# Matrix 0 of a batched product: transposes and roundings of its first row tile cut into blocks, new order on VectorE

### Which function is being tuned?

```python
def reference(x, itok, T):              # x: (16, 512, 512), itok: (16,), T: (100, 512, 512), all float32 but itok
    Tb = T[itok - 1]
    return x + jnp.einsum('bij,bjk->bik', Tb, x)
```

### What was edited?

Matrix 0's row tiles are taken in the order 3, 2, 1, 0 of the four rows that lie in one partition, so that the block of the first row tile that holds the diagonal is the last of its four blocks. Those four blocks are transposed into four PSUM banks, each transpose announced by itself; the first three need only the load, the last one the added diagonal. ScalarE rounds them in three pieces (1, 2 and 1 blocks), VectorE takes their rest in two (3 and 1), and x's rest for matrix 0 in four pieces in place of two. The products of the first row tile are issued in the order in which these pieces come. The idle matmuls become 13, all ahead of the first transpose, on a tile of zeros that VectorE fills; three on the identity behind the first transposes go away. On VectorE the four transposes of matrix 1 are spread among the lo parts of matrices 0 and 1, where before they stood ahead of most of them. ScalarE's order around matrix 1 is changed likewise. GpSimd no longer waits for VectorE's diagonal before it adds its own. Transfers and their sizes stay the same; the first turn of SyncE's loop is written out. The buffers of PSUM are declared as two tensors of four banks in place of eight of one. In the matrices behind the first, in row tile 0, both lo·hi pairs now come before the hi·lo products.

```diff
-    WARM_UP, KEEP_WARM = 9, 3
+    WARM_UP = 13
...
+        idle_operand = sb("idle_operand", [P, P], F32)
...
+        def Tt0_ps(r):
+            if r == 0:
+                return acc_ps[1][:, :, 0:P]
+            bank = acc_ps[0][:, C - 1] if r == 1 else acc_ps[1][:, r - 1]
+            return bank.rearrange("p (c m) -> p c m", c=C)
...
+        def diagonal_of_T0(r):
+            return T0_rows[:, r, C - 1 - r::C]
...
                                         pattern=[[-1, P * BLK // D], [0, D // BLK]],
                                         channel_multiplier=1).then_inc(mask_built, 1)
 
-            pool.wait_ge(T0_ready, 1)
             for r in range(1, C):
                 pool.wait_ge(T0_loaded[r], MOVED)
-                own = T0_rows[:, r, r::C]
-                nc.gpsimd.tensor_tensor(own, own, identity[:], ALU.add).then_inc(T0_ready, 1)
+                own = diagonal_of_T0(r)
+                nc.gpsimd.tensor_tensor(own, own, identity[:], ALU.add).then_inc(T0_rest_ready, 1)
             pool.wait_ge(mask_built, G + 1)
 
             def add_identity(s, loads):
...
             load_T(picked(1), 1)
             load_x(1, 1)
             reload(2, 0, used_before=False)
-            with sp.Fori(0, RELOAD_TURNS) as turn:
+            reload(3, 1)
+            store(0, 0)
+            reload(4, 0)
+            store(1, 1)
+            with sp.Fori(1, RELOAD_TURNS) as turn:
                 for s in range(SLOTS):
                     b = turn * SLOTS + s
...
                                 product(s, r, c, Tt_lo, x_hi)
+                        for half in range(HALVES):
                             pe.wait_ge(x_lo_ready, b * HALVES + half + 1)
-                            for c in cs:
+                            for c in range(half * HC, (half + 1) * HC):
                                 last = product(s, r, c, Tt_hi, x_lo, last=(c == C - 1))
                     else:
                         for c in range(C):
...
                         last = half_product(bank, c, Tt_lo, x_hi, cols, last=(c == C - 1))
                     last.then_inc(multiplied, 1)
 
+            def transpose_first_block(c):
+                nc.tensor.transpose(Tt0_ps(0)[:, c], T0_rows[:, 0, columns(c)], identity[:]).then_inc(T0_transposed, 1)
+
             def transpose_T0(r):
 
-                pe.wait_ge(T0_ready, r + 1)
+                pe.wait_ge(T0_rest_ready, r)
                 for c in range(C):
-                    last = nc.tensor.transpose(Tt0_ps[r][:, c], T0_rows[:, r, c::C], identity[:])
+                    last = nc.tensor.transpose(Tt0_ps(r)[:, c], T0_rows[:, r, columns(c)], identity[:])
                 last.then_inc(T0_transposed, 1)
 
             def first_stage():
 
+                pe.wait_ge(T0_loaded[0], MOVED)
+                for c in range(C - 1):
+                    transpose_first_block(c)
+                pe.wait_ge(T0_ready, 1)
+                transpose_first_block(C - 1)
+
+                pe.wait_ge(x_hi_ready, 1)
+                pe.wait_ge(Tt0_hi_parts_ready, 1)
+                product(0, 0, 0, Tt_hi, x_hi, first=True)
+                pe.wait_ge(Tt0_hi_parts_ready, 2)
+                product(0, 0, 1, Tt_hi, x_hi)
+                pe.wait_ge(x0_right_hi_ready, 1)
+                product(0, 0, 2, Tt_hi, x_hi)
+                pe.wait_ge(x0_lo_0_ready, 1)
+                product(0, 0, 0, Tt_hi, x_lo)
                 pe.wait_ge(Tt_hi_ready, 1)
-                for half, ready in enumerate((x_hi_ready, x0_right_hi_ready)):
-                    pe.wait_ge(ready, 1)
-                    for c in range(half * HC, (half + 1) * HC):
-                        product(0, 0, c, Tt_hi, x_hi, first=(c == 0))
+                product(0, 0, 3, Tt_hi, x_hi)
+                pe.wait_ge(x_lo_ready, 1)
+                product(0, 0, 1, Tt_hi, x_lo)
+                pe.wait_ge(Tt0_lo_part_ready, 1)
+                for c in range(C - 1):
+                    product(0, 0, c, Tt_lo, x_hi)
+                pe.wait_ge(Tt_lo_ready, 1)
+                product(0, 0, 3, Tt_lo, x_hi)
                 transpose_T0(1)
-                pe.wait_ge(Tt_lo_ready, 1)
-                for c in range(C):
-                    product(0, 0, c, Tt_lo, x_hi)
-                for half in range(HALVES):
-                    pe.wait_ge(x_lo_ready, half + 1)
-                    for c in range(half * HC, (half + 1) * HC):
-                        last = product(0, 0, c, Tt_hi, x_lo, last=(c == C - 1))
-                last.then_inc(multiplied, 1)
+                pe.wait_ge(x0_lo_2_ready, 1)
+                product(0, 0, 2, Tt_hi, x_lo)
+                pe.wait_ge(x_lo_ready, HALVES)
+                product(0, 0, 3, Tt_hi, x_lo, last=True).then_inc(multiplied, 1)
                 for r in range(1, C):
                     pe.wait_ge(Tt_hi_ready, r + 1)
+                    if r == C - 1:
+
+                        pe.wait_ge(Tt_lo_ready, 2)
                     for c in range(C):
                         product(0, r, c, Tt_hi, x_hi, first=(c == 0))
                         product(0, r, c, Tt_hi, x_lo)
...
-
-
+                    nc.tensor.matmul(acc_ps[1][:, C - 1, 0:P], idle_operand[:], idle_operand[:], start=True, stop=True)
+
+
+
+            pe.wait_ge(idle_zeroed, 1)
+            warm_up(WARM_UP)
             pe.wait_ge(identity_ready, 1)
-            warm_up(WARM_UP)
-
-
-            transpose_T0(0)
-            warm_up(KEEP_WARM)
+
+
             first_stage()
             stage(1, 1)
             with pe.Fori(1, TURNS) as turn:
...
-                act.wait_ge(T0_transposed, r + 1)
-                nc.scalar.copy(Tt_hi[0][:, r], Tt0_ps[r]).then_inc(Tt_hi_ready, 1)
+                act.wait_ge(T0_transposed, C + r)
+                nc.scalar.copy(Tt_hi[0][:, r], Tt0_ps(r)).then_inc(Tt_hi_ready, 1)
...
             nc.scalar.dma_start(x_sb[0][:], x_rows[0]).then_inc(x_loaded[0], 16)
             act.wait_ge(x_loaded[0], MOVED)
             round_x(0, 0)
-            round_T0(0)
+            act.wait_ge(T0_transposed, 1)
+            nc.scalar.copy(Tt_hi[0][:, 0, 0], Tt0_ps(0)[:, 0]).then_inc(Tt0_hi_parts_ready, 1)
+            act.wait_ge(T0_transposed, 3)
+            nc.scalar.copy(Tt_hi[0][:, 0, 1:3], Tt0_ps(0)[:, 1:3]).then_inc(Tt0_hi_parts_ready, 1)
+            act.wait_ge(T0_transposed, 4)
+            nc.scalar.copy(Tt_hi[0][:, 0, 3], Tt0_ps(0)[:, 3]).then_inc(Tt_hi_ready, 1)
             round_T0(1)
-            take(0, 0, 0)
+            take_first(0)
             round_T0(2)
-            take(0, 0, 1)
+            take_first(1)
+            round_T0(3)
+            take_first(2)
+            round_T(1, 1, 0)
             act.wait_ge(x_loaded[1], MOVED)
             round_x(1, 0)
-            round_T0(3)
             round_x(1, 1)
-            round_T(1, 1, 0)
-            take(0, 0, 2)
+            take_first(3)
             round_T(1, 1, 1)
             round_T(1, 1, 2)
-            take(0, 0, 3)
             round_T(1, 1, 3)
             stage(1, 1, 2, None)
...
                         rest_of_x(b, s, r - 1)
                 rest_of_T(b, s, C - 1)
 
+            def rest_of_x0(c):
+                return nc.vector.tensor_tensor(x_lo[0][:, c], x_sb[0][:, c], x_hi[0][:, c].bitcast(F32), ALU.subtract)
+
+            def rest_of_first_T(cs):
+                return nc.vector.tensor_tensor(Tt_lo[0][:, 0, cs], Tt0_ps(0)[:, cs], Tt_hi[0][:, 0, cs].bitcast(F32),
+                                               ALU.subtract)
+
+            nc.vector.memset(idle_operand[:], 0.0).then_inc(idle_zeroed, 1)
             dve.wait_ge(x_loaded[0], MOVED)
             nc.vector.tensor_copy(x_hi[0][:, halves(1)], x_sb[0][:, halves(1)]).then_inc(x0_right_hi_ready, 1)
             dve.wait_ge(identity_ready, 1)
             dve.wait_ge(T0_loaded[0], MOVED)
-            own = T0_rows[:, 0, 0::C]
+            own = diagonal_of_T0(0)
             nc.vector.tensor_tensor(own, own, identity[:], ALU.add).then_inc(T0_ready, 1)
-            rest_of_x(None, 0, 0)
-            rest_of_T(0, 0, 0, from_sb=False)
-            rest_of_x(None, 0, 1)
+            dve.wait_ge(x_hi_ready, 1)
+            rest_of_x0(0).then_inc(x0_lo_0_ready, 1)
+            rest_of_x0(1).then_inc(x_lo_ready, 1)
+            dve.wait_ge(Tt0_hi_parts_ready, 2)
+            rest_of_first_T(slice(0, 3)).then_inc(Tt0_lo_part_ready, 1)
+            dve.wait_ge(Tt_hi_ready, 1)
+            rest_of_first_T(slice(3, 4)).then_inc(Tt_lo_ready, 1)
+            dve.wait_ge(x0_right_hi_ready, 1)
+            rest_of_x0(2).then_inc(x0_lo_2_ready, 1)
+            rest_of_x0(3).then_inc(x_lo_ready, 1)
             rest_of_T(0, 0, 1, from_sb=False)
+            rest_of_T(0, 0, 2, from_sb=False)
 
             dve.wait_ge(T_ready, 1)
             transpose(1, 0)
+            rest_of_T(0, 0, 3, from_sb=False)
             transpose(1, 1)
-            rest_of_T(0, 0, 2, from_sb=False)
-            transpose(1, 2)
-            transpose(1, 3)
-            rest_of_T(0, 0, 3, from_sb=False)
```

(50 more changed lines are left out.)

### What does the profiler show before the change?

One profiled execution on the slowest core, in us unless ns is written; L12 is line 12 of the kernel. 1 busy time (PEld: TensorE's weight loads), 2 busy tenths in 40 slices (PEclk: granted clock), 3 DMA queues, 4 the chain that ended last, 5 costly groups with the idle time before them and its releaser, 6 DMA issues.

```text
span 187.8 us, 2712 instructions
## 1 busy us (share of the span) xinstructions
PE 181.6 (97%) x820; PEld 151.1 (80%) x820; DVE 140.3 (75%) x158; ACT 101.1 (54%) x161; POOL 13.7 (7%) x29
## 2 busy tenths in 40 slices
PE   6699999999999999999999999999999999999993
PEld 6587888888888888888888888888888888888883
DVE  0738989799776977879598787989797987879000
ACT  2326935582835538384463838475565728474221
POOL 4401010101000010100101010100201010100000
PEclk9999999999999999999999999999999999999999
DMA  5999989999999999999999999999999999750623
GB/s 211 313 233 392 184 277 235 398 206 396 218 346 260 263 341 191 381 216 293 308 241 371 214 356 244 335 288 318 318 274 351 223 388 211 266 227 0 246 89 112
DMA packets 37447, 50.40 MB, mean 268 GB/s; under 512 B 1602, under 2 KB 32578, under 8 KB 33474
## 3 DMA queue, kind: packets, MB, share of 16 engines
q1 hardware_dynamic: 37154, 49.16, 95.5%
q10 hardware_dynamic: 288, 1.18, 1.7%
HBM read 33.55 MB, written 16.78 MB: 268 GB/s over the span
## 4 chain that ended last, share of the span: by engine, by line
PE 89%; DMA 4%; SPq 3%; DVE 1%; issue 1%; POOL 0%; ACT 0%
PE acc_ps L240 88%; DMA T_sb<-in_L_cond_T_dram 3%; PE acc_ps L268 2%; SPq L186 1%; SPq L211 1%; DVE Tt_sb L409 1%; DMA itok_sb<-in_itok_B_dram 1%; SPq L177 1%; DVE Tt_lo L427 0%; POOL T_sb L166 0%; ACT y_sb L400 0%
## 5 line engine op out<-in xcount | busy, mean ns | idle before, releaser
L240 PE MATMUL acc_ps<-x_hi,Tt_hi 128*128 128x512 f32 x252 | 92.8, 390 | 0.0
L240 PE MATMUL acc_ps<-x_lo,Tt_hi 128*128 128x512 f32 x252 | 92.7, 389 | 0.0
L409 DVE STREAM_TRANSPOSE Tt_sb<-T_sb 128x512 f32<-128x512 f32 x60 | 65.1, 1112 | 10.0 <-POOL T_sb L166 10.0
L240 PE MATMUL acc_ps<-x_hi,Tt_lo 128*128 128x512 f32 x252 | 70.1, 390 | 0.3 <-DVE Tt_lo L427 0.3
L240 PEld LDWEIGHTS acc_ps<-x_hi,Tt_hi 128*128 128x128 f32 x252 | 47.2, 188 | 10.2 <-ACT Tt_hi L347 0.6
L240 PEld LDWEIGHTS acc_ps<-x_hi,Tt_lo 128*128 128x128 f32 x252 | 47.1, 188 | 10.1 <-DVE Tt_lo L427 0.5
L240 PEld LDWEIGHTS acc_ps<-x_lo,Tt_hi 128*128 128x128 f32 x252 | 47.3, 188 | 9.8
L427 DVE TENSOR_TENSOR Tt_lo<-Tt_sb,Tt_hi 128x512 fp32r<-128x512 f32 x60 | 41.5, 694 | 17.6 <-ACT Tt_hi L352 15.6
L352 ACT CAST Tt_hi<-Tt_sb 128x512 fp32r<-128x512 f32 x60 | 37.1, 620 | 31.2 <-DVE Tt_sb L409 31.2
L342 ACT CAST x_hi<-x_sb 128x1024 fp32r<-128x1024 f32 x31 | 32.6, 1052 | 35.1 <-DMA out_dram<-y_sb 30.6
L357 ACT COPY y_sb<-acc_ps 128x512 f32<-128x512 f32 x63 | 36.7, 583 | 10.5 <-PE acc_ps L240 10.3
(11 more groups left out here) (17 smaller groups left out, 12.3 us busy)
## 6 DMA issues: line engine op xcount, KB each, us to landing
T_sb<-in_L_cond_T_dram SPq DMA_DIRECT2D x60, 256.0 KB, 7.5
x_sb<-in_x_dram SPq DMA_DIRECT2D x15, 1024.0 KB, 8.3
out_dram<-y_sb SPq DMA_DIRECT2D x15, 1024.0 KB, 10.3
x_sb<-in_x_dram ACTq DMA_DIRECT2D x1, 1024.0 KB, 4.8
T_rows<-in_L_cond_T_dram SPq DMA_DIRECT2D x4, 256.0 KB, 3.6
out_dram<-y_sb SPq DMA_DIRECT2D x3, 256.0 KB, 2.5
out_dram<-y_sb SPq DMA_DIRECT2D x1, 128.0 KB, 1.9
out_dram<-y_sb ACTq DMA_DIRECT2D x1, 128.0 KB, 2.0
```

The lines of the kernel that those rows point to most:

```text
L240: return nc.tensor.matmul(acc_ps[s][r][:], T_part[s][:, r, c], x_part[s][:, c], start=first, stop=last)
L409: nc.vector.transpose(Tt_sb[:, r].rearrange("p c (a h) -> p h c a", a=BLK), T_sb[s][:, r::C].rearrange("p h (n c) -> p h c n", n=BLK)).the ...
```

### What were the times without the change?

| | before |
|---|---|
| time, median of 3 runs | 191.17 us (191.17 to 193.57) |
| the profiled execution: its time, its span | 189.85 us, 187.8 us |
| TensorE matmul busy | 181.6 us, 97% of the span |
| VectorE, ScalarE busy | 75%, 54% |
| granted TensorE clock | 9 (90% or more) in all 40 slices |
| DMA | 50.40 MB, mean 268 GB/s |
| share of TensorE in the chain that ended last | 89% |

### Did it help?

New time over old: 0.9927, so faster.

| | before | after |
|---|---|---|
| median | 191.42 us (189.98 to 196.1) | 189.47 us (189.12 to 198.16) |
| runs | 20 | 20 |
| ratio after/before | | 0.9927, 95% interval 0.9899 to 0.9955 |
| profiled execution: time, span | 189.85 us, 187.8 us | 189.91 us, 188.1 us |

The kernel became 0.7% faster, about 1.4 us by the ratio, and the two profiled executions do not show it: their spans are 187.8 and 188.1 us. The spans of the timed executions do. The middle one of the changed kernel is 187.5 us, and 15 of the 17 that the comparison uses lie between 187.3 and 188.1. The middle one of the kernel before, in the series that ran beside the first experiments, is 188.9 us, with 187.9 the lowest. Executions more than 1.5% above the fastest of the same kernel are left out of all comparisons.

A forecast was written before the change was run, and what follows sets the result against it. The prediction took TensorE alone to bound the kernel from 17.61 us on, so an earlier matrix 1 reaches the end: 1.2 - 0.9 + 0.9, about 1.2 us, giving 189.9 us, with a range of 188.9 to 191.1.

The forecast's parts named there:

- From 17.61 us on TensorE alone bounds the kernel, and an earlier matrix 1 reaches the end: Behind 17.61 us TensorE never waits: 724 matmuls take 164.45 us, so all of an earlier matrix 1 start reaches the end.
- The first product starts 1.2 us earlier: Matrix 0's start: three transposes beside the diagonal's addition and a quarter-width first cast; first product near 7.0 us, before 8.24.
- Waits of 0.8 to 1.0 in and behind the first row tile take most of that back: Matrix 0: pieces of x_lo, Tt_lo and the second row tile's cast arrive slower than products use them; 0.8 to 1.0 us.
- The new orders save 0.9: Matrix 0: VectorE's new order removes the third row tile's wait for Tt_lo and that for the last cast; 0.9 us.
- The strongest way to a slower end is that the first row tile falls to the low rate, for 2.7 us: Matrix 0's gappy first row tile at half rate: 12 products cost 2.7 us more, kernel about 192.6 us.
- the total of 1.2 us: Sum for matrix 1's start: 1.2 - 0.9 + 0.9, about 1.2 us earlier, near 20.2 us where before 21.42.
- Matrix 1's later transposes find room: Matrix 1's later transposes should find room, as its row tiles are needed 2.7 us apart.

### Why the prediction came out right, and what it did not see

**The main cause.** Matrix 1 begins earlier, behind it TensorE alone sets the pace, and three parts of the change bring that about. The largest by estimate, which the first profile does not show, is the longer stretch of idle matmuls: 0.5 to 0.8 of the measured gain of 1.4 us (ratio 0.9927, 0.9899 to 0.9955). In three of five profiled executions of kernels with 9 idle matmuls TensorE worked the first transposes and products of matrix 0 at its low rate, in none of five with 13. The unchanged kernel, profiled twice, had its four first transposes in 0.75 us and then in 1.13, and began matrix 1 1.3 us later the second time, with the first rows of T there at about the same time (6.38 and 6.46 us). The whole change with 9 idle matmuls put back kept a ratio of only 0.9958 (0.9927 to 0.999) to the kernel before; the idle matmuls alone gave 0.9959 (0.9919 to 0.9999). Three in five of 1.2 to 1.3 us is 0.75 us; what the traces leave over from the other two parts is 0.5.

The shares are estimates. The intervals of the timed differences are about as wide as the differences, so the share of the idle matmuls rests on the traces and the times together, and it may be a third as well as three fifths. The times do not rank it above the new orders: with the old orders put back in the changed kernel, the ratio was 0.9966 (0.9931 to 1.0001), 0.75 us short of the whole change. And one kernel does not fit well: with the idle matmuls and the orders but no blocks, four of ten spans were 189.0 to 189.7 us and the others 187.3 to 187.7. That part stays open.

**The rest, in traces.** The orders of VectorE, ScalarE and TensorE give 0.56 us: with them alone, from the arrival of T's first rows to matrix 1 passed 14.48 us in place of 15.04, and the ratio was 0.9974 (0.9943 to 1.0006). The blocks add 0.36 us: 14.54 without them, 14.18 with. 0.7 + 0.56 + 0.36 is 1.6 us, against 1.4 measured.

Both sizes come back in the other traces. From the arrival to the first product of row tile 1, at the high rate, passed 5.21 to 5.29 us in four executions without blocks and 4.78 to 4.81 in three with them. From there to matrix 1 passed 9.26 to 9.39 us in four with the new orders and 9.69 to 10.04 in four with the old ones. Only the kernel with 4 idle matmuls had 9.27 with the old orders, as its row tile 1 came so late that nothing was left to wait for. At the low rate row tile 1 came 6.10 us behind the arrival with the blocks, and 6.57, 7.08 and 7.69 without.

**The steps of the prediction.** "From 17.61 us on TensorE alone bounds the kernel, and an earlier matrix 1 reaches the end": held. The 724 products behind that point took 164.18 us after and 164.45 before, and no new wait came in the matrices behind.

"The first product starts 1.2 us earlier": 1.0, counted from the arrival of T's first rows (0.85 us behind it, before 1.86). "Waits of 0.8 to 1.0 in and behind the first row tile take most of that back": 0.6, as row tile 0 lasted 3.94 us in place of 3.35. Net 0.4 where 0.3 was forecast.

"The new orders save 0.9": mis-sized. From row tile 1 on the stretch went from 9.83 to 9.39 us, 0.44 saved. The 0.9 counted all waiting of matrix 0, the first row tile's too, and supposed that it would go to nothing; the changed kernel still waits for ScalarE's casts of row tiles 1 to 3.

"The strongest way to a slower end is that the first row tile falls to the low rate, for 2.7 us": the mechanism and its signature were right, but it was put on the wrong kernel and priced too high. It is the kernel before that had this, and the profile that the prediction stood on was an execution without it. The price was 1.2 to 1.3 us at the start of matrix 1, as the low rate ended behind 4 to 8 of the 12 products. This step failed, and it hid a term of 0.5 to 0.8 us. That the total of 1.2 us came out near 1.4 is luck: the orders had been counted too high by about what the idle matmuls were counted too low.

There were two hints. The profiled execution took 189.85 us, 1.3 us less than the median of 191.17. And the prediction read the 18 records of its idle matmuls, 3.83 us in all, as 0.213 us each up to the end. From one start to the next they were 0.213 only up to 4.65 us and 0.11 from 4.83 on: the rate had risen before any real work began. In the second execution the same 18 took 4.21 us, and it had not. Four of them, from 4.65 us on, in the first and in the second execution:

```profile
4.65 0.68 PE L320 MATMUL acc_ps<-identity 128*128 128x128 f32 x4
```

```profile
4.66 1.06 PE L320 MATMUL acc_ps<-identity 128*128 128x128 f32 x4
```

"Matrix 1's later transposes find room": held with the loads as they are. With matrix 1's T made to land 4.75 us later the changed kernel waited 1.6 us in matrix 0's last row tile, whose lo part VectorE still takes behind matrix 1's first transpose, and the kernel before began the same 724 products 4.7 us later.

What was not tried apart: GpSimd's dropped wait, SyncE's written-out turn, the order of products in the later matrices, and whether the earlier start of the idle matmuls or their number does it.

### What carries over to other kernels?

Before trusting a profile as the base of a sum, hold its own time against the median: where it is better by as much as the gain in question, the usual execution holds a cost that the page doesn't show. Where TensorE has to be at its full rate when the data comes, let the idle work reach up to the first real work with some to spare, and look in the idle matmuls' own records for the moment when they become quick; four more small matmuls cost 0.1 us here (0.54 us from the diagonal's addition to the first transpose in place of 0.44), as TensorE waited for the load for most of that time anyway. An in-order engine should not have the next matrix's work, with a load behind it, ahead of the last pieces of this one; and cutting a first tile into blocks gains only what the producers of the other blocks can keep up with.

### What did the runs show that was not expected?

The granted clock does not show the low rate at the start. The two executions of the kernel before, each from 6.4 to 8.8 us (us, then busy time and instructions of PE, PEld, DVE, ACT, POOL, then PEclk, DMA share, GB/s), the one with quick transposes first:

```profile
6.40:8.80 2.40, 1.97 (x12) 1.71 (x13) 2.07 (x3) 0.82 (x2) 1.71 (x3) 1.00 0.83 284
```

```profile
6.40:8.80 2.40, 1.90 (x9) 1.90 (x10) 1.78 (x4) 1.00 (x2) 1.30 (x1) 1.00 0.78 267
```

```profile
22.30:24.00 1.70, 1.66 (x6) 1.38 (x7) 1.70 (x2) 0.42 (x1) 0.00 (x0) 0.86 1.22 212
24.00:26.00 2.00, 2.00 (x6) 1.52 (x5) 2.00 (x4) 1.20 (x3) 0.00 (x0) 0.50 0.69 117
26.00:28.00 2.00, 2.00 (x8) 1.59 (x8) 2.00 (x3) 0.09 (x1) 1.41 (x1) 0.76 0.03 8
```

0.50 is 1.2 GHz. The 724 products took 166.04 us in place of 164.45: that fall cost 1.6 us on top of the wait. The mean granted clock of this execution is 0.991. The landing of matrix 0's first rows, issued at the same 2.97 us, varied from 6.3 to 7.5 us between executions, which is more than either the orders or the blocks are worth.
